# Another order of one attention and feed-forward program on one Trainium2 core: transposes ahead of scores, layer-norm pieces and copies at other heads

## The chip, the cores and the metric

The kernel runs on one core of a Trainium2 chip. TensorE (PE) multiplies and transposes, VectorE (DVE), ScalarE (ACT) and GpSimd (POOL) do the elementwise work, and SyncE (SP) issues every DMA. The metric is the device time of one execution in microseconds (us), lower is better.

## The reference, cut to what matters

```python
# 8 sequences, S = 512 tokens, D = 256, H = 16 heads of DH = 64, fp32
h = (x - mu) * rsqrt(var + eps) * ln_scale + ln_bias
c_q, c_kv = h @ w_down_q.T, h @ w_down_kv.T              # rank 128
q, k, v = c_q @ w_up_q.T, c_kv @ w_up_k.T, c_kv @ w_up_v.T
q, k = rope(q), rope(k)
attn = softmax(q @ k.T / 8)                              # per head, 512 x 512
x = layernorm(x + (concat_heads(attn @ v) @ w_out.T + x))
h = silu(x @ w1.T * s1) * (x @ w2.T * s2)                # ternary weights
h = gelu(h @ h1.T * sh1); h = gelu(h @ h2.T * sh2)
x = layernorm(x + h @ w3.T * s3)
```

## The kernel before, in words

There are two stages. The attention stage takes the eight sequences one after another and ends, per sequence, with rows that have been normalised twice. The network stage then runs the feed-forward part. No barrier stands between them: each engine runs its attention program and goes on to its network program, and only semaphores hold it.

Each engine's attention program is a prologue and eight bodies (`seqs`): `body(0, first=True)`, a hardware loop over sequences 1 to 6, and `body(7, last=True)`. A body has 16 heads. The four engines run unsynchronised, each in its own written order. Values that need fp32 accuracy are split into two parts (hi and lo), so every product is two or three matmuls.

What a head h does:

- `scores` (L589) writes ps_s for head **h+1** in two pairs of token tiles, S0 and S1, four matmuls each. DVE's `maxes` (L802) and ACT's `exps` (L688) turn each pair into `ex`. All four tiles of `ex` of a head must be there before its first transpose (wait in `transposes`, kt = 0). The next S0 needs only the first pair of exps.
- `transposes` T0 to T3 (L602) turn `ex` of head h into one of two buffers of ps_t; ACT copies it (`pt_his`, L697) and DVE subtracts the copy to get the low part (`pt_los`, L808). T2 waits for the low part of T0, T3 for that of T1.
- `values` V0 to V3 (L615, L616) multiply with v. V(k) waits for the low part of T(k); V0 also waits for ACT's copy of the head before (`copy_pv`, L704 and L705) out of ps_v.

Between these fixed steps stand numbered places (0 to 10 on PE, 0 to 7 on ACT, 0 to 6 on DVE). The tables `PE_PLACES`, `ACT_PLACES` and `DVE_PLACES` say what each engine does at each place of each head. The names in them:

- `("qk", w, e, g)`: a piece of q (w = 0) or k (w = 1), half e, of head group g (four heads). PE L550, copied by ACT to `rq` (L739).
- `("hi", w, g)`: ACT's copy (L717) of the rotated q or k to `hl`. POOL stands on both sides of it: it multiplies `rq` by cos and sin (L375, L376) and combines (L381, L382) before, and writes the low part of `hl` after (`rope_los`, L392). Then SP spreads `hl` over q_st or k_st with 16 DMAs (`moves`, L411 and L414). There is one `hl`, so the next `hi` waits until those DMAs have landed.
- `("v", t, half)` (L541, L728, L858), `("hT", d)` (L527), `("c", i)` (L532): the pieces of v, of the transposed norm and of the two down projections. `("rb", p)` (L557, L865): the softmax denominators of head pair p, multiplied on DVE with `ua`, for which POOL's `add_parts(p)` (L971) must be done. `("out", half, t)` (L563): output projection, added into `xr`.
- DVE alone: `("rinv", p)`, `("ln", 1 or 2, i)` (piece i of six of a layer norm, four instructions each, all at L170; the last one rewrites `xn` or `xr`) and `("look", i)` (L942; ORs the bits of a chunk of the network weights, from which a flag is made that chooses between two forms of the network).

All pieces of PE outside the heads share one bank, ps_m: a piece starts only when the engine that empties the piece before it has done so (`misc`).

In the last body, pieces of "the next sequence" fall away. `IN_LAST` puts others in their place: `("x", 0)` (L568) in place of `("v", 0, 0)`, and `("x", 1)` in place of `("v", 1, 0)`, which transpose the first sequence's rows for the network out of `xf`. SP loads `xf` in `load_network` (L462), which stands after `moves(b, 1, 3)` in its program.

```python
PE  head: 0 S0 1 T0 2 T1 3 S1 4 T2 5 V0 6 V1 7 T3 8 V2 9 V3 10
ACT head: 0 copy_pv 1 hi0 2 hi1 3 exps0 4 hi2 5 hi3 6 exps1 7
DVE head: 0 max0 lo0 2 lo1 3 max1 4 lo2 5 lo3 6
```

(digits are places, hi and lo are `pt_his` and `pt_los`)

Of the kernel before, what the change touches and what calls it, by code (L numbers as in the profile page):

```python
# [1346 lines left out]
```

## Time and profile before

| what | us |
|---|---|
| median of three runs | 1870.92 (1869.51 to 1874.4) |
| the profiled execution | 1876.09 |
| its span (first to last instruction) | 1874.3 |
| PE busy, of the span | 1732.6 (92%) |
| DVE, ACT, POOL busy | 1209.8 (65%), 1232.2 (66%), 699.3 (37%) |
| first body begins (SP's first L471) | 88.2 |
| network stage begins on PE | 1202.3 |

The profiled execution lies 5.2 us above the median of the runs; its rows are used for durations, and a difference worked out from them is set against the median. The page says how much of the span each engine was busy; whether a change in the order of one stage is worth anything is read from the waits in that stage. Busy times of matmuls overlap (eight products of an `out` piece are shown as 1.89 us in the timeline and take 1.73), so PE's own pace is taken from starts.

### The profile page before, as it was taken

Reading aid. Unit: us, or ns where it says so; the run is one execution under the profiler, and the core shown is the slowest. Engines: PE = TensorE matmul, PEld = TensorE weight load, DVE = VectorE, ACT = ScalarE, POOL = GpSimd, SP = SyncE. Lnnn points to the kernel's source line nnn. Section 1 sums busy time; section 2 is a strip of 40 time slices with the busy share of each in tenths; the row PEclk is TensorE's granted clock in tenths of the full one; section 3 lists DMA queues with packets and bytes.
Section 4 is the critical chain, followed back from the end, with each engine's and each line's share of the span. In section 5 each row is a group of like instructions: output and inputs, shape, how many; then the busy total and the mean of one; then the engine's idle time right before and its main releaser. Section 6 shows DMA issues by size and latency. Waiting matters only on the chain.

```text
span 1874.3 us, 28843 instructions
## 1 busy us (share of the span) xinstructions
PE 1732.6 (92%) x8513; PEld 1385.8 (74%) x8513; DVE 1209.8 (65%) x2087; ACT 1232.2 (66%) x2497; POOL 699.3 (37%) x498
## 2 busy tenths in 40 slices
PE   3489989999999999999999997999999999999997
PEld 1367867777777777776776875888888888888886
DVE  4378789789789789789789778633342424334242
ACT  1379878878888888888878887634443544445342
POOL 0266656666666666666666662000000000000000
PEclk9889999999999999999999999999999999999999
DMA  3454544554554554544544545500000000000000
GB/s 123 105 113 99 134 111 107 136 125 107 143 116 109 144 112 112 146 107 115 148 102 114 143 98 144 242 17 0 23 1 23 22 0 22 0 22 3 20 12 13
DMA packets 72323, 160.93 MB, mean 86 GB/s; under 512 B 18576, under 2 KB 32144, under 8 KB 70544
## 3 DMA queue, kind: packets, MB, share of 16 engines
q1 hardware_dynamic: 72208, 159.74, 33.0%
q8 instruction: 31, 0.51, 0.1%
q14 instruction: 84, 0.69, 0.1%
HBM read 50.61 MB, written 19.92 MB: 38 GB/s over the span
## 4 chain that ended last, share of the span: by engine, by line
PE 55%; POOL 12%; issue 12%; DVE 11%; SPq 4%; ACT 3%; DMA 2%; DVEq 0%; POOLq 0%; ACTq 0%
PE bank L1108 31%; PE ps_s L589 5%; PE ps_t L602 4%; PE bank_y L1108 3%; DVE pt_lo L808 3%; POOL hl L392 3%; PE ps_v L615 3%; POOL rm L376 3%; SPq L411 3%; PE ps_v L616 2%; PE ps_m L550 2%; PE ps_m L563 2%; DVE negmax L802 2%; POOL ua L971 2%; POOL rm L375 2%
## 5 line engine op out<-in xcount | busy, mean ns | idle before, releaser
L808 DVE TENSOR_TENSOR pt_lo<-ps_t,pt_hi 128x512 fp32r<-128x512 f32 x512 | 337.0, 684 | 56.3 <-ACT pt_hi L697 54.6
L688 ACT ACTIVATE ex<-ps_s,negmax 128x512 f32<-128x512 f32 x512 | 348.8, 695 | 35.5 <-DVE negmax L802 34.8
L802 DVE TENSOR_REDUCE negmax<-ps_s 128x2 f32<-128x1024 f32 x256 | 311.2, 1216 | 78.4 <-PE ps_s L589 67.6
L697 ACT ACTIVATE pt_hi<-ps_t 128x512 fp32r<-128x512 f32 x512 | 293.4, 600 | 61.1 <-PE ps_t L602 47.4
L602 PE MATMUL ps_t<-ident,ex 128*128 128x128 f32 x2048 | 294.6, 274 | 21.3 <-DVE pt_lo L808 20.9
L602 PEld LDWEIGHTS ps_t<-ident,ex 128*128 128x128 f32 x2048 | 246.9, 141 | 80.6 <-DVE pt_lo L808 33.4
L589 PE MATMUL ps_s<-k_st,q_st 128*128 128x512 f32 x1024 | 295.1, 411 | 4.1 <-DMA k_st<-hl 4.1
L615 PE MATMUL ps_v<-pt_hi,v_st 128*128 128x512 f32 x512 | 238.8, 466 | 39.3 <-DVE pt_lo L808 37.4
L1214 ACT ACTIVATE whole<-bank,sc 128x512 f32<-128x512 f32 x128 | 88.1, 688 | 249.7 <-PE bank L1108 249.6
L1108 PE MATMUL bank<-act_b,w_r 128*128 128x512 f32 x1024 | 233.4, 389 | 0.0
L1108 PE MATMUL bank<-act_a,w_r 128*128 128x512 f32 x1024 | 233.4, 389 | 0.0
L392 POOL TENSOR_TENSOR hl<-rm,hl 128x1024 fp32r<-128x1024 f32 x61 | 145.5, 2385 | 204.7 <-ACT hl L717 204.7
L1108 PEld LDWEIGHTS bank<-act_a,w_r 128*128 128x128 f32 x1024 | 192.2, 188 | 39.9
L1108 PEld LDWEIGHTS bank<-act_b,w_r 128*128 128x128 f32 x1024 | 192.2, 188 | 39.9
L589 PEld LDWEIGHTS ps_s<-k_st,q_st 128*128 128x128 f32 x1024 | 188.4, 193 | 40.6 <-issue 4.8
L375 POOL TENSOR_TENSOR rm<-rq,cs 128x512 f32<-128x512 f32 x122 | 161.2, 1321 | 152.5 <-DVE hl L392 75.5
L1241 DVE TENSOR_TENSOR act_a<-whole,act_a 128x512 fp32r<-128x512 f32 x128 | 88.1, 688 | 188.6 <-ACT act_a L1193 187.8
L616 PE MATMUL ps_v<-pt_lo,v_st 128*128 128x512 f32 x512 | 203.9, 398 | 0.0
L615 PEld LDWEIGHTS ps_v<-pt_hi,v_st 128*128 128x128 f32 x512 | 97.1, 190 | 92.7 <-DVE pt_lo L808 81.6
L376 POOL TENSOR_TENSOR rm<-rq,cs 128x512 f32<-128x512 f32 x122 | 162.6, 1333 | 0.0
L971 POOL TENSOR_TENSOR ua<-ua,ub 128x512 f32<-128x512 f32 x64 | 82.3, 1286 | 142.9 <-ACT ub L705 142.9
L1241 DVE TENSOR_TENSOR act_b<-whole,act_b 128x512 fp32r<-128x512 f32 x64 | 43.5, 691 | 136.0 <-ACT act_b L1193 136.0
(106 smaller groups left out, 2482.6 us busy)
## 6 DMA issues: line engine op xcount, KB each, us to landing
k_st<-hl SPq DMA_DIRECT2D x512, 128.0 KB, 2.4
q_st<-hl SPq DMA_DIRECT2D x512, 64.0 KB, 2.0
w_dram<-wf SPq DMA_DIRECT2D x8, 1408.0 KB, 6.4
xn<-wf SPq DMA_DIRECT2D x16, 512.0 KB, 3.9
...
```

Source lines behind the costliest of these rows:

```text
L375: ops.tensor_tensor(rm[:, 2 * e, :], rq[:, e, :], (cos, sin)[e], ALU.mult)
L376: ops.tensor_tensor(rm[:, 2 * e + 1, :], rq[:, e, :], (sin, cos)[e], ALU.mult).then_inc(rope_mul, 1)
L392: ops.tensor_tensor(hl[:, :, 1, :], rm[:, 0:2, :], hl[:, :, 0, :].bitcast(F32), ALU.subtract).then_inc(rope_lo, 1)
L589: ins = nc.tensor.matmul(ps_s[:, t, :], q_st[:, slot, t * P:(t + 1) * P], k_st[:, slot, part, :], start=part == 0, stop=part == 1)
L602: ins = nc.tensor.transpose(ps_t[:, kt % 2, t * P:(t + 1) * P], ex[:, h % 2, t, kt * P:(kt + 1) * P], ident[:])
L615: nc.tensor.matmul(ps_v[:], v_st[:, kt, h, :], pt_hi[:, kt % 2, :], start=kt == 0, stop=False)
L616: nc.tensor.matmul(ps_v[:], v_st[:, kt, h, :], pt_lo[:, kt % 2, :], start=False, stop=kt == TT - 1).then_inc(pv_done, 1)
L688: nc.scalar.activation(ex[:, h % 2, t, :], ps_s[:, t, :], ACT.Exp, bias=negmax[:, h % 2, t:t + 1], accum_out=rsum[:, h, t:t + 1]).then_inc ...
L697: nc.scalar.activation(pt_hi[:, kt % 2, :], ps_t[:, kt % 2, :], ACT.Copy).then_inc(pt_hi_done, 1)
L802: nc.vector.tensor_reduce(negmax[:, h % 2, 2 * pair:2 * pair + 2], ps_s[:, 2 * pair:2 * pair + 2, :], AX.X, ALU.max, negate=True).then_inc ...
L808: nc.vector.tensor_tensor(pt_lo[:, kt % 2, :], ps_t[:, kt % 2, :], pt_hi[:, kt % 2, :].bitcast(F32), ALU.subtract).then_inc(pt_lo_done, 1)
L1108: ins = nc.tensor.matmul(dst, w, xp, start=k + part == 0, stop=k + part == k_tiles)
```

## The change

The fixed steps of a head stand in another order, and so does almost every row of the three tables:

```python
PE  head: T0 1 S0 2 T1 3 S1 4 T2 5 V0 6 T3 V1 8 V2 9 V3 10
ACT head: 0 hi0 1 copy_pv 2 hi1 3 exps0 4 hi2 5 hi3 exps1 7
DVE head: 0 lo0 1 max0 2 lo1 3 max1 4 lo2 5 lo3 6
```

The diff, with the tables cut to the rows that are spoken of:

```diff
 PE_PLACES = [
...
-    {3: [('out', 1, 1)], 6: [('rb', 0)], 8: [('out', 1, 2)], 10: [('qk', 1, 1, 2)]},
-    {4: [('qk', 0, 0, 3)], 8: [('out', 1, 3)], 10: [('hT', 0)]},
...
-    {4: [('qk', 0, 0, 0)], 7: [('rb', 3)], 9: [('qk', 0, 1, 0)]},
-    {4: [('qk', 1, 0, 0)], 8: [('v', 0, 0)]},
...
+    {5: [('out', 1, 1)], 8: [('out', 1, 2)]},
+    {1: [('rb', 0)], 3: [('hT', 0)], 6: [('qk', 0, 0, 3)], 8: [('qk', 0, 1, 3)]},
...
+    {3: [('qk', 0, 0, 0)], 5: [('v', 0, 0)], 8: [('rb', 3), ('qk', 0, 1, 0)]},
+    {8: [('out', 0, 0)]},
...
 ACT_PLACES = [
...
-    {0: [('c', 0)], 2: [('v', 2, 1)], 4: [('v', 3, 1)], 7: [('hi', 1, 3)]},
-    {0: [('c', 1)], 4: [('qk', 0, 0, 0)], 7: [('qk', 0, 1, 0)]},
...
-    {0: [('v', 0, 0)], 4: [('hi', 0, 0)], 7: [('qk', 1, 1, 0)]},
...
+    {},
+    {0: [('c', 1)], 2: [('hi', 1, 3), ('qk', 0, 0, 0)], 3: [('v', 0, 0)]},
...
+    {0: [('hi', 0, 0)], 3: [('qk', 1, 0, 0)]},
...
 DVE_PLACES = [
...
-    {0: [('ln', 1, 4), ('rinv', 1)], 3: [('ln', 1, 5)], 6: [('out', 1, 3)]},
...
-    {0: [('rinv', 2), ('ln', 2, 2), ('hT', 1)], 3: [('rb', 2)], 6: [('ln', 2, 3)]},
...
+    {1: [('ln', 1, 5)], 3: [('out', 1, 1)]},
...
+    {0: [('ln', 2, 2), ('ln', 2, 3), ('ln', 2, 4), ('v', 3, 1)], 3: [('rb', 2)]},
...
+    {0: [('ln', 2, 5), ('c', 1)], 3: [('v', 0, 0)], 4: [('rb', 3)]},
...
+    {0: [('look', 1)], 4: [('rb', 5)], 6: [('v', 1, 0)]},
...
+    {0: [('out', 0, 3), ('look', 2)], 2: [('v', 2, 0)], 5: [('rb', 6)]},
+    {6: [('rinv', 7), ('v', 3, 0)]},
 ]
-IN_LAST = {("v", 0, 0): ("x", 0), ("v", 1, 0): ("x", 1), ("v", 2, 0): ("low",), ("v", 3, 0): ("flag",)}
+IN_LAST = {("v", 0, 0): ("x", 0), ("v", 1, 0): ("x", 1), ("v", 3, 0): ("flag",)}
 
@@ sync, body
                 moves(b, 0, 3)
+                if not first:
+                    store_x1(b - 1)
                 load_look(b, 0, last)
+                if not first:
+
+                    sp.wait_ge(x1_stored, 16 * b)
+                    load_xr(b)
                 moves(b, 1, 3)
                 if last:
                     load_network()
-                if not first:
-                    store_x1(b - 1)
                 load_look(b, 1, last)
@@ tensor, body
                 for h in range(H):
-                    place(h, 0)
+                    transposes(b, h, 0)
+                    place(h, 1)
                     next_scores(h, 0)
-                    place(h, 1)
-                    transposes(b, h, 0)
...
                     place(h, 6)
+                    transposes(b, h, 3)
                     values(b, h, 1)
-                    place(h, 7)
-                    transposes(b, h, 3)
                     place(h, 8)
@@ vector, look: the mask and the maximum of the low bits, before at ('low',), now in the last look
+                    if last and i == len(CHECKS) - 1:
+
+                        dve.wait_ge(chunk_seen, LOOKS * NB + 1)
+                        nc.vector.tensor_scalar(low_bits[:], low_bits[:], LO_MASK, None,
+                                                ALU.bitwise_and).then_inc(flag_steps, 1)
+                        dve.wait_ge(flag_steps, 1)
+
+                        dve.wait_ge(done["c"], 2 * NB)
+                        nc.vector.tensor_reduce(low[:], low_bits[:], AX.X, ALU.max).then_inc(flag_steps, 1)
@@ gpsimd, body (one of several such swaps of add_parts and rope_los)
                 combine(pool, nc.gpsimd, b, 0, 3)
+                add_parts(b, 2)
                 rope_los(pool, nc.gpsimd, b, 0, 3)
-                add_parts(b, 2)
```

Three places, as the built programs have them. First DVE at the start of the loop's body (head 0), before:

```order
L349 UNCONDITIONAL_BRANCH
L349 ISA
L802 TENSOR_REDUCE negmax<-ps_s 128x2
L807 ISA
L808 TENSOR_TENSOR pt_lo<-ps_t,pt_hi 128x512
L807 REGISTER_ALU
L808 TENSOR_TENSOR pt_lo<-ps_t,pt_hi 128x512
L840 ISA
L865 TENSOR_TENSOR at<-ps_m,ua 128x512
L801 REGISTER_ALU
L802 TENSOR_REDUCE negmax<-ps_s 128x2
```

and now (L798 is the old L802, L804 the old L808, L844 the old L858, L851 the old L865):

```order
L844 TENSOR_TENSOR v_st<-ps_m,v_st 128x8x64
L349 UNCONDITIONAL_BRANCH
L349 ISA
L804 TENSOR_TENSOR pt_lo<-ps_t,pt_hi 128x512
L797 ISA
L798 TENSOR_REDUCE negmax<-ps_s 128x2
L803 REGISTER_ALU
L804 TENSOR_TENSOR pt_lo<-ps_t,pt_hi 128x512
L797 REGISTER_ALU
L798 TENSOR_REDUCE negmax<-ps_s 128x2
L826 ISA
L851 TENSOR_TENSOR at<-ps_m,ua 128x512
```

The first low part stands ahead of the first maximum, and the last thing ahead of the loop's branch is now the low part of v.

Second, PE in the last body around `("x", 0)` (L568). Before, it stands in head 9, between T3 and V2:

```order
L589 MATMUL ps_s<-k_st,q_st 128x512 x4
L602 MATMUL ps_t<-ident,ex 128x128 x8
L589 MATMUL ps_s<-k_st,q_st 128x512 x4
L602 MATMUL ps_t<-ident,ex 128x128 x4
L615 MATMUL ps_v<-pt_hi,v_st 128x512
L616 MATMUL ps_v<-pt_lo,v_st 128x512
L615 MATMUL ps_v<-pt_hi,v_st 128x512
L616 MATMUL ps_v<-pt_lo,v_st 128x512
L602 MATMUL ps_t<-ident,ex 128x128 x4
L568 MATMUL ps_m<-ident,xf 128x128 x4
```

and now in head 8, behind T2 and ahead of V0:

```order
L602 MATMUL ps_t<-ident,ex 128x128 x4
L589 MATMUL ps_s<-k_st,q_st 128x512 x4
L602 MATMUL ps_t<-ident,ex 128x128 x4
L589 MATMUL ps_s<-k_st,q_st 128x512 x4
L602 MATMUL ps_t<-ident,ex 128x128 x4
L568 MATMUL ps_m<-ident,xf 128x128 x4
L615 MATMUL ps_v<-pt_hi,v_st 128x512
L616 MATMUL ps_v<-pt_lo,v_st 128x512
```

It moved up by a head and by half a head's steps.

Third, ACT in the last body at the same place, head 8. Now `("hi", 1, 3)` (L714, the old L717) stands inside head 8 behind `copy_pv`, and ACT's copy of `("x", 0)` (L730, the old L733) two instructions later; before, L717 stood at the end of head 7, ahead of `copy_pv`:

```order
L694 ACTIVATE pt_hi<-ps_t 128x512
L701 ACTIVATE ua<-ps_v 64x512
L702 ACTIVATE ub<-ps_v 64x512
L714 ACTIVATE hl<-rm 128x2x512
L694 ACTIVATE pt_hi<-ps_t 128x512
L730 ACTIVATE xT<-ps_m 128x512
L685 ACTIVATE ex,rsum<-ps_s,negmax 128x512 x2
```

What SP's queue holds between the two, `moves(b, 1, 3)` and then the load of `xf`, stands as before.

## Rows read from the trace of the kernel before

**Rows 1.** --windows: us, busy of each engine, TensorE clock; a loop body and the last body.

```profile
508.92:648.33 139.41, 131.23 (x698) 103.61 (x697) 120.17 (x196) 118.01 (x259) 91.15 (x64) 1.00 0.50 123
1067.50:1202.30 134.80, 119.12 (x636) 95.16 (x634) 103.80 (x167) 106.48 (x233) 52.21 (x37) 0.97 0.48 136
```

**Rows 2.** Waits of PE in that loop body: us in total, times, longest.

```profile
PE ps_v L615 <- DVE pt_lo L808: 3.0, 3, 1.8
PE ps_t L602 <- DVE pt_lo L808: 2.1, 3, 1.3
PE ps_m L541 <- DVE c_lo L852: 1.7, 1, 1.7
```

**Rows 3.** Chain that ended last, same body: start us, us each piece took.

```profile
517.45 0.92 PE ps_s L589 x4
518.37 0.44 PE ps_t L602 x4
518.81 0.70 PE ps_m L550 x3
...
527.28 1.73 PE ps_m L563 x8
...
579.03 1.98 PE ps_m L532 x4
```

**Rows 4.** --lines of the same body: busy us, mean ns, idle before.

```profile
L688 ACT ACTIVATE ex<-ps_s,negmax 128x512 f32<-128x512 f32 x64 | 43.6, 695 | 4.1 <-DVE negmax L802 4.0
L808 DVE TENSOR_TENSOR pt_lo<-ps_t,pt_hi 128x512 fp32r<-128x512 f32 x64 | 42.1, 683 | 5.1 <-ACT pt_hi L697 5.0
L802 DVE TENSOR_REDUCE negmax<-ps_s 128x2 f32<-128x1024 f32 x32 | 38.9, 1215 | 8.0 <-PE ps_s L589 5.2 <-issue 2.6
L697 ACT ACTIVATE pt_hi<-ps_t 128x512 fp32r<-128x512 f32 x65 | 37.3, 601 | 5.8 <-PE ps_t L602 4.4 <-PE ps_v L616 0.8
...
L392 POOL TENSOR_TENSOR hl<-rm,hl 128x1024 fp32r<-128x1024 f32 x8 | 19.1, 2385 | 26.6 <-ACT hl L717 26.6
...
L971 POOL TENSOR_TENSOR ua<-ua,ub 128x512 f32<-128x512 f32 x8 | 10.3, 1287 | 11.3 <-ACT ub L705 11.3
```

**Rows 5.** Timeline at the loop's branch (end of one body, start of the next).

```profile
507.71 0.59 ACT L704 ACTIVATE ua<-ps_v 64x512 f32<-64x512 f32 x1 [1.32 <-PE ps_v L616]
...
509.65 1.23 DVE L802 TENSOR_REDUCE negmax<-ps_s 128x2 f32<-128x1024 f32 x1 [2.65 <-issue]
...
511.53 0.66 PE L602 MATMUL ps_t<-ident,ex 128*128 128x128 f32 x4 [1.32 <-DVE pt_lo L808]
```

**Rows 6.** Timeline: last piece of the first and of the second norm, and POOL.

```profile
540.09 3.71 DVE L170 TENSOR_SCALAR xn<-xn,ln_mv,ln_y 128x256 f32<-128x256 f32 x4
540.76 1.28 POOL L381 TENSOR_TENSOR rm<-rm 128x512 f32<-128x512 f32 x1
...
596.25 1.37 DVE L170 TENSOR_SCALAR xr<-xr,ln_mv,ln_y 128x256 f32<-128x256 f32 x4
```

**Rows 7.** Page, DMA issues: count, size, us from issue to landing.

```profile
k_st<-hl SPq DMA_DIRECT2D x512, 128.0 KB, 2.4
```

**Rows 8.** Timeline of the first body: ACT waits for a landing.

```profile
89.64 1.06 ACT L717 ACTIVATE hl<-rm 128x1024 fp32r<-128x1024 f32 x1 [6.70 <-DMA q_st<-hl]
```

**Rows 9.** Timeline of the last body, heads 8 and 9: ACT, SP, PE.

```profile
1137.38 1.07 ACT L717 ACTIVATE hl<-rm 128x1024 fp32r<-128x1024 f32 x1
...
1140.94 10.29 SPq L414 DMA_DIRECT2D k_st<-hl  x16
...
1151.29 0.57 SPq L462 DMA_DIRECT2D xf<-x_dram  x1
...
1154.97 0.73 PE L568 MATMUL ps_m<-ident,xf 128*128 128x128 f32 x4 [4.12 <-DMA xf<-x_dram]
...
1155.92 0.63 PE L616 MATMUL ps_v<-pt_lo,v_st 128*128 128x512 f32 x1
```

**Rows 10.** Timeline at the end of the last body: flag on DVE.

```profile
1198.55 0.14 DVE L836 TENSOR_SCALAR general<-low 1x1 int32<-1x1 f32 x1
```

More of the change, by code:

```diff
@@ L72 @@
 PE_PLACES = [
[16 rows of a table removed]
+    {3: [('qk', 0, 0, 2)], 6: [('rb', 7)], 8: [('out', 1, 0)], 9: [('qk', 0, 1, 2)]},
+    {2: [('v', 0, 1)], 6: [('qk', 1, 0, 2)], 9: [('qk', 1, 1, 2)]},
+    {5: [('out', 1, 1)], 8: [('out', 1, 2)]},
[6 rows of a table added]
+    {8: [('out', 0, 0)]},
[3 rows of a table added]
+    {6: [('out', 0, 2)], 8: [('out', 0, 3)]},
+    {2: [('v', 2, 0)], 5: [('qk', 1, 0, 1)], 8: [('rb', 6)], 9: [('qk', 1, 1, 1)]},
+    {8: [('v', 3, 0)]},
 ]
 ACT_PLACES = [
[16 rows of a table removed]
[7 rows of a table added]
+    {},
[5 rows of a table added]
+    {},
+    {0: [('hi', 0, 1)], 2: [('v', 2, 0)], 4: [('qk', 1, 0, 1)], 7: [('qk', 1, 1, 1)]},
+    {7: [('v', 3, 0)]},
 ]
 DVE_PLACES = [
[12 rows of a table removed]
-    {0: [('rinv', 5)], 3: [('rb', 5)], 6: [('look', 2)]},
-    {0: [('out', 0, 0)], 3: [('v', 2, 0)], 6: [('out', 0, 1), ('rinv', 6)]},
-    {3: [('rb', 6)], 6: [('out', 0, 2)]},
-    {3: [('v', 3, 0)], 6: [('rinv', 7), ('out', 0, 3)]},
[9 rows of a table added]
+    {0: [('rinv', 4)], 6: [('out', 0, 0), ('look', 0)]},
+    {4: [('rb', 4)]},
+    {3: [('rinv', 5)], 6: [('out', 0, 1)]},
+    {0: [('look', 1)], 4: [('rb', 5)], 6: [('v', 1, 0)]},
+    {4: [('out', 0, 2)], 6: [('rinv', 6)]},
+    {0: [('out', 0, 3), ('look', 2)], 2: [('v', 2, 0)], 5: [('rb', 6)]},
+    {6: [('rinv', 7), ('v', 3, 0)]},
 ]
@@ L489, in body @@
                 load_look(b, 2, last)
-                if not first:
-                    sp.wait_ge(x1_stored, 16 * b)
-                    load_xr(b)
                 if not last:
@@ L639, in place @@
                     for key, of in keys(PE_PLACES, h, i, first, last):
-                        if key[0] != "low":
-                            misc(b + of, key)
+                        misc(b + of, key)
                 def next_scores(h, pair):
@@ L775, in body @@
                     place(h, 0)
+                    pt_his(b, h, 0)
+                    place(h, 1)
                     copy_prev(h)
-                    place(h, 1)
-                    pt_his(b, h, 0)
                     place(h, 2)
@@ L786, in body @@
                     pt_his(b, h, 3)
-                    place(h, 6)
                     next_exps(h, 1)
@@ L821, in misc @@
                 what = key[0]
-                if what == "low":
-                    dve.wait_ge(chunk_seen, LOOKS * NB + 1)
-                    nc.vector.tensor_scalar(low_bits[:], low_bits[:], LO_MASK, None,
-                                            ALU.bitwise_and).then_inc(flag_steps, 1)
-                    dve.wait_ge(flag_steps, 1)
-                    dve.wait_ge(done["c"], 2 * NB)
-                    nc.vector.tensor_reduce(low[:], low_bits[:], AX.X, ALU.max).then_inc(flag_steps, 1)
-                    return
                 if what == "flag":
@@ L944, in look @@
                                                 ALU.bitwise_or).then_inc(chunk_seen, 1)
+                    if last and i == len(CHECKS) - 1:
[5 more added lines that the diff above has]
+                        nc.vector.tensor_reduce(low[:], low_bits[:], AX.X, ALU.max).then_inc(flag_steps, 1)
                 for h in range(H):
                     place(h, 0)
+                    pt_los(b, h, 0)
+                    place(h, 1)
                     next_maxes(h, 0)
[L949 removed]
                     place(h, 2)
@@ L1010, in body @@
                     combine(pool, nc.gpsimd, b + 1, 0, 0)
-                add_parts(b, 4)
                 if not last:
                     rope_los(pool, nc.gpsimd, b + 1, 0, 0)
+                add_parts(b, 4)
                 if not last:
@@ L1019, in body @@
                     combine(pool, nc.gpsimd, b + 1, 1, 0)
-                add_parts(b, 5)
                 if not last:
                     rope_los(pool, nc.gpsimd, b + 1, 1, 0)
+                add_parts(b, 5)
                 if not last:
@@ L1028, in body @@
                     combine(pool, nc.gpsimd, b + 1, 0, 1)
-                add_parts(b, 6)
                 if not last:
                     rope_los(pool, nc.gpsimd, b + 1, 0, 1)
+                add_parts(b, 6)
                 if not last:
```

3 lines of the change are left out of this document (1 added, 2 removed), and 58 rows, old and new, of tables (ACT_PLACES, DVE_PLACES, PE_PLACES).

## The prediction

> **What bounds the kernel now.** The change touches the attention stage alone, so I read first the busy times by stretch [rows 1]: in a body of the loop, 139.4 us long, PE is busy 131, DVE 120, ACT 118 and POOL 91. No engine leaves much room, and PE's busy time counts overlapping matmuls. PE's real work comes from the chain, where a piece's length is its own pace [rows 3]: a score pair 0.92 us (so 0.23 a matmul), a transposed tile 0.44, a q, k or v piece 0.70, an output piece 1.73, the two c pieces 1.98. A head's fixed steps are 2 × 0.92 + 4 × 0.44 + 8 × 0.23 = 5.4 to 5.5 us. A body has 16 heads and 24 pieces of 0.70, 8 of 1.73, ten of 0.44 (rb, hT) and the c pieces: 87.4 + 16.8 + 13.8 + 4.4 + 2.0 = 124.5. The order can't change this sum. What it can change is the rest, some 14.9 us per body, of which the list of waits names 7 in three groups, nearly all for DVE [rows 2]; the remainder is restarts and waits too short to be listed.
>
> **How a head runs in either order.** From the durations [rows 4] (ex 0.70, low part 0.68, maximum of a pair 1.22, ACT's copy 0.60; about 0.2 from a matmul's end to its reader, an estimate from the starts in the timeline, and less than 0.1 between the others) I followed a head without pieces. Before: S0, maximum, low parts 0 and 1, second maximum, exps, low parts 2 and 3, V3: 6.9 us. After: T0 now waits for all exps of its head, low part 0 comes 1 us earlier, low part 1 and the second maximum do not, and exps1 ends the head: 7.2. Both exceed PE's 5.5, so about 1.5 us of pieces is free in a head, and the moved score pair costs about 0.2 us in thin heads and nothing in full ones. T3 ahead of V1 changes nothing: both wait for low part 1, and ACT's copy of T3 needs V1 done anyway.
>
> **The loop's body, head by head.** I walked all 16 heads of the new tables in the same way. What PE loses in each, against its own work (for before, the distance from one S0 to the next on PE's timeline less the head's work):
>
> - Heads 15 and 0, around the loop's branch. Before, DVE starts 2.65 us after its last instruction and T2 stands 1.3 us for a low part [rows 5]; the two heads lose 2.0 together. In the new order the low part of v stands last, and it waits for ACT, which copies v behind its last exps; DVE comes back about 3.7 us after those exps. Low part 0 is now first, which spares T2 the 1.2 us of a maximum, but the whole head hangs on it: rb 7, piece 0 of the norm (1.4) and output piece stand on DVE behind one another. I get 7.25 + 11.6 us for 6.2 + 9.1 of work: 3.5 lost.
> - Where DVE's last norm piece falls on a busy POOL, four instructions take 3.71 us; where POOL is idle, 1.37 [rows 6]. The first costs PE 1.8 us in head 3, and the piece ahead of c_lo costs 1.7 in head 7 [rows 2]. Put at heads 2 and 6, both find POOL waiting for `hi`. Heads 2 to 4 and 7 lose 1.8 instead of 6.7.
> - Head 6 begins with three norm pieces and v ahead of low part 0: 1.3 lost, before 0.8.
> - Head 8: `hi(1,3)` is now inside it. POOL's low part (2.39) and `add_parts(3)` (1.29) follow [rows 4], until 7.2 us into the head; DVE stands at rb 3 for it with low part 2 behind. 1.8 lost, before 0.5.
> - Head 10: `hi(0,0)` must wait for the landing of k. From `hi` to the next: 1.07 + 2.39 [rows 4], 16 DMAs issued in about 10 us, the last landing 2.4 us after its issue [rows 7], 15.4 in all. That such a wait stops ACT the first body shows: 6.70 us before L717 [rows 8]. The new places leave 14.3 between the two: 1.1 of wait, 1.3 lost in the head, before 0.9.
> - Head 12: `look(1)` stands at the head's start beside POOL's low part: 1.2 lost (0.5 if it goes first, 2.0 if not), before none.
> - The other heads (1, 5, 9, 11, 13, 14): 2.5 lost, before 3.5.
>
> Sum after: 3.5 + 1.8 + 1.3 + 1.8 + 1.3 + 1.2 + 2.5 = 13.4, before 14.4 (by the same count; the 0.5 to 14.9 is rounding of PE's pace). **Each body gains 1.0 us**, with an uncertainty of 2.5 a body: the waits that I add are each right to some tenths, but there are 16 heads. Eight bodies: −8 us (−28 to +12).
>
> On the norm pieces the Trainium skill has a rule ("SBUF — State Buffer", section on the two separate sides): DVE and GpSimd share a port pair as an exclusive lock, held for a whole instruction, so the other fully blocks. The trace agrees: 3.71 against 1.37 us for the same four instructions [rows 6]. If their length were fixed instead, a moved piece would keep its wait and the body would be some 2 us slower.
>
> **The last body, once.** Before, `("x", 0)` stands in head 9; PE waits 4.12 us there for `xf` [rows 9]. The load's start is set by a chain: L717 at 1137.38, POOL, 16 DMAs of `moves(7,1,3)` from 1140.94 over 10.29 us, load at 1151.29, PE at 1154.97, so 17.6 us from `hi(1,3)` to `("x", 0)` [rows 9]. SP's order there is as before. But `hi(1,3)` starts now 2.4 us into head 8 and `("x", 0)` is due 3.5 us into it: PE would stand until 2.4 + 17.6 = 20.0, a stall of **16.5 us where 4.1 was**: +12.4. ACT's and DVE's parts of the piece stand ahead of exps0 and of the second maximum, so nothing runs on beside it. After such a wait matmuls go at half pace for a while (0.43 us from start to start, as 1155.92 [rows 9] and the row after it), before as after, so it is not counted twice. The mask and maximum for the flag (1.1 us on DVE) now open head 14: +0.8. The flag itself is made behind low part 3 of head 15, where before it was ready at 1198.7 [rows 10], 3.6 us before the network's first matmul (1202.3); PE reads it between V3 and the network. Bounds 0.4 (only DVE's part) and 3.6 us (what hid it); I take 1.2, near the lower, as PE went over without a gap. The first body and the prologue: 0; its wait for the landing [rows 8] is the same.
>
> **Sum.** −8 + 12.4 + 0.8 + 1.2 = +6.4 on the profiled execution (1876.1), less what the stall gives: POOL and SP catch up in head 9 and 10, where `hi` isn't wanted any more, about −1, and thinner heads in the last body, about −1. **+4.4.** The median of the runs is 1870.9, so about **1875**. Differences under 0.3% (5.6 us) can't be told from none in this kernel.
>
> **The rivals.**
>
> 1. *The bodies gain more* (3 to 5 us each). For: the three largest waits, 5.6 us per body [rows 2], do vanish, and my walk adds waits of tenths in each head, perhaps too many. Against: DVE and ACT have less than 20 us of idle time each, so work displaced returns elsewhere. Everything else comes to +12.4 (4.4 + 8). Eight times −4 with it: −20, 1851; at −3: 1859.
> 2. *Slower: DVE's return from the branch takes the place of the norm's waits.* Head 0 has low part 0, rb 7, norm piece, output and low parts 2 and 3 in one DVE line starting only 3.7 us in. If v's low part comes 1 us later than I have it, or heads 8, 10 and 12 cost 1 us more each, the body is slower by 1 to 2 us: +8 to +16, with the +12.4 of the rest 1891 to 1899. It decides from 0 gain a body on: 1883.
> 3. *The stall in the last body isn't there* (something loads `xf` or frees SP earlier than the chain says). Nothing in the order speaks for it. Then −8 + 0.8 + 1.2 − 1: 1864.
>
> **How the numbers follow.** My case (within −5 to +10) has 0.45: 0.30 of it within 5.6 us, 0.15 above. Rival 1: 0.22, of which 0.20 faster. Rival 2: 0.26, of which 0.25 slower. Rival 3: 0.07, faster. Together faster 0.27, same 0.33, slower 0.40. Cases of both signs share most of the chance; my case alone spans 1866 to 1881. The range 1860 to 1889 takes in rival 1 at 3 us a body and rival 2 at half a microsecond a body lost, and leaves two in ten out.
>
> **What would show it.** Right: in the last body PE's longest wait is about 16 us before L568 for `xf`; from body to body of the loop some 138 us; the 3.7 us at L170 on `xn` shrinks to about 1.5; the waits of PE for c_lo are gone; PE's largest wait in a loop body is for the low part in head 0, and DVE's idle time "issue" stays at some 2.6. ACT waits about 1 us before the copy to `hl` in head 10. Wrong: no long wait before L568, or a body under 136 or over 140 us.

## The result, and the profile after

The changed kernel takes 1884.87 us (median of 4 runs, 1883.58 to 1885.92), the kernel before 1872.1 beside it: a ratio of 1.0068, 95% interval 1.0051 to 1.0086. It is slower by 12.8 us, where +4 was forecast. The profiled executions have spans of 1884.1 and 1874.3 us. Line numbers have moved: pt_lo is L804 now (L808 before), the maxima L798 (L802), pt_hi L694 (L697), `hi` L714 (L717), `at` L851 (L865), the network's matmuls L1104 (L1108).

The page's busy times of the changed kernel, for the whole span:

```profile
PE 1741.7 (92%) x8513; PEld 1375.4 (73%) x8513; DVE 1150.1 (61%) x2087; ACT 1237.8 (66%) x2497; POOL 691.9 (37%) x498
```

The same two stretches as in [rows 1] (windows: length, busy of PE, PEld, DVE, ACT, POOL, clock, DMA share, GB/s), from the last value product of one body to that of the next:

```profile
499.50:638.70 139.20, 131.92 (x698) 101.99 (x696) 111.22 (x197) 118.87 (x260) 90.19 (x64) 1.00 0.50 123
1059.30:1209.00 149.70, 121.33 (x646) 94.05 (x646) 102.65 (x167) 107.92 (x238) 52.28 (x37) 0.94 0.43 121
```

DVE is busy 9 us less in a loop body, for the same work, and yet this body is no shorter. So something took back what the new places gave. Added up over the eight bodies (from the start of the last low-part product of head 15 to the next one's; the first body from that product of its head 0), they take 1108.2 us before and 1115.1 after: the first seven together 6.3 less, the last 13.1 more. The other 2.9 us of the 9.8 between the spans lie behind them. Of the 6.3 us, the first two bodies gave 6.9; the next five, which stand behind the loop's branch, gave nothing (699.3 us before, 699.9 after). The medians of the runs lie 3 us further apart than these two profiled executions.

How a loop body's 16 heads divide, read off PE's timeline at the same product of each head (body 3 of 0 to 7):

```
head       0     1    2     3     4    5    6    7     8     9    10   11   12   13   14   15   sum
before   10.4   8.1  10.6  10.8  7.6  8.1  8.4  10.9   7.8  7.4  7.5  8.1  8.4  8.4  8.3  8.6  139.4
after    14.1   8.1   9.1   8.3  8.5  8.2  9.4   7.3  10.2  7.3  8.1  7.9  7.9  9.0  8.8  7.0  139.2
```

Head 0 alone is 3.7 us longer (14.1 to 15.6 us in bodies 2 to 6), heads 2, 3 and 7 are 7.6 shorter, and heads 4, 6 and 8 together 4.3 longer. The waits of PE in that body, which answer to [rows 2]:

```profile
PE ps_t L602 <- DVE pt_lo L804: 3.4, 2, 3.3
PE ps_m L550 <- DVE at L851: 1.5, 2, 1.1
PE ps_m L563 <- DVE at L851: 0.7, 1, 0.7
```

The wait for c_lo is gone, and so is most of that of the value products; one wait of 3.3 us stands for them. The timeline at the loop's branch, as [rows 5]:

```profile
637.54 0.59 SPq L471 DMA_DIRECT2D w_dram<-wf  x1
...
638.44 0.40 SPq L418 DMA_DIRECT2D xn<-x  x1
...
639.38 0.69 DVE L844 TENSOR_TENSOR v_st<-ps_m,v_st 128x512 fp32r<-128x512 f32 x1 [0.53 <-ACT v_st L725]
...
645.17 0.69 DVE L804 TENSOR_TENSOR pt_lo<-ps_t,pt_hi 128x512 fp32r<-128x512 f32 x1 [5.10 <-issue]
...
645.92 1.12 PE L602 MATMUL ps_t<-ident,ex 128*128 128x128 f32 x4 [3.43 <-DVE pt_lo L804]
```

DVE comes back 5.10 us after its last instruction of the body, where it took 2.65 [rows 5], and its first instruction is now the low part for which T2 waits. That is not all that the wait costs. Windows of one microsecond behind it show PE busy all the time, at a granted clock of 0.50, so 1.2 GHz of the 2.4:

```profile
649.00:650.00 1.00, 1.00 (x5) 0.90 (x4) 1.00 (x3) 0.00 (x0) 0.09 (x1) 0.50 0.90 201
650.00:651.00 1.00, 1.00 (x4) 0.81 (x3) 1.00 (x4) 0.46 (x1) 0.00 (x0) 0.50 0.90 197
651.00:652.00 1.00, 1.00 (x5) 0.81 (x5) 0.37 (x1) 1.00 (x4) 0.00 (x0) 0.79 1.06 225
```

In the kernel before, the six microseconds behind the branch (511.5 to 517.5) ran at 1.00. What else happens while DVE is away is in the transfers from 638 to 646 us (queue, packets, MB, share of 16 engines; then issue to landing):

```profile
q1 hardware_dynamic: 672, 1.97, 70.6%
q14 instruction: 4, 0.03, 1.4%
...
w_dram<-wf SPq DMA_DIRECT2D x1, 1408.0 KB, 7.1
xn<-x SPq DMA_DIRECT2D x1, 512.0 KB, 7.5
```

The profile counts packets of an instruction queue (q14) among the transfers. Between DVE's last instruction of the body, which ends at 640.07, and its next one none of them starts for 3.0 us; the last ones ahead of DVE's start come at 643.0 to 643.5. Windows 640 to 643 and 643 to 643.5:

```profile
q1 hardware_dynamic: 118, 1.20, 96.6%
...
q1 hardware_dynamic: 133, 0.13, 76.4%
q14 instruction: 2, 0.02, 9.3%
```

The trace doesn't say which engine such a packet is for. That these carry the code that DVE waits for is an inference, from the fact that DVE's start follows them by 1.7 to 2.1 us in all five branches of this kernel and by 1.1 to 1.5 in the kernel before. SP had the copy of 1.4 MB and the load of `xn` out at 637.5 and 638.4, before DVE's last instruction of the body. In the kernel before, SP issued that copy at 508.92, as it was still at its moves until then; the data queue was about half busy (49.8% from 507 to 508.5), and the instruction packets ran from 506 to 508.2, the last of them 1.1 us after DVE's last instruction. The Trainium skill ("Advanced Engine Details and Errata", section "Control Flow Timing") puts a compare-and-branch at some 108 ns; here DVE, where it passes the loop's branch, stands still for 2.3 to 2.9 us in the kernel before and for 4.9 to 5.3 in the changed one, so the stall is not the branch instruction. The loop runs sequences 1 to 6, so there are five such branches, ahead of bodies 2 to 6. Body 1 and the last body have no such restart; in body 1 DVE waits 2.19 us for `xn` instead, whose load stands behind the copy.

The last body, which answers to [rows 9]:

```profile
1130.98 1.06 ACT L714 ACTIVATE hl<-rm 128x1024 fp32r<-128x1024 f32 x1 [0.78 <-DMA q_st<-hl]
...
1134.49 5.61 SPq L414 DMA_DIRECT2D k_st<-hl  x9
...
1144.83 0.58 SPq L462 DMA_DIRECT2D xf<-x_dram  x1
...
1148.71 1.09 PE L568 MATMUL ps_m<-ident,xf 128*128 128x128 f32 x4 [17.63 <-DMA xf<-x_dram]
1149.84 0.60 ACT L730 ACTIVATE xT<-ps_m 128x512 fp32r<-128x512 f32 x1 [17.18 <-PE ps_m L568]
```

From `hi(1,3)` to the transpose of `x` it is 17.7 us, as before; only the transpose is now due 17.6 us before that. And the end, where the flag stands between attention and network ([rows 10] before):

```profile
1209.43 0.14 DVE L822 TENSOR_SCALAR general<-low 1x1 int32<-1x1 f32 x1
1210.74 3.35 PE L1104 MATMUL bank<-xT,w_r 128*128 128x512 f32 x8 [1.31 <-issue]
```

PE stood 1.3 us for the flag, and the first eight matmuls of the network took 3.35 us, 2.07 before: the granted clock was 0.57 in that stretch, 1.00 before. Together these are most of the 2.9 us.

The norm's last pieces, at 3.71 and 1.37 us before [rows 6], both find POOL waiting:

```profile
523.96 1.37 DVE L170 TENSOR_SCALAR xn<-xn,ln_mv,ln_y 128x256 f32<-128x256 f32 x4
...
571.96 1.37 DVE L170 TENSOR_SCALAR xr<-xr,ln_mv,ln_y 128x256 f32<-128x256 f32 x4
```

### The profile page after: what moved, and what is told of

The parts are those of the page before. It is cut to its first block, busy times and chain, and to the rows that moved or that the text cites. A ratio compares the mean times of both kernels' runs of the same rounds, so it can differ in the third digit from the quotient of the medians.

```text
span 1884.1 us, 28831 instructions
## 1 busy us (share of the span) xinstructions
PE 1741.7 (92%) x8513; PEld 1375.4 (73%) x8513; DVE 1150.1 (61%) x2087; ACT 1237.8 (66%) x2497; POOL 691.9 (37%) x498
## 4 chain that ended last, share of the span: by engine, by line
PE 55%; issue 15%; POOL 11%; SPq 8%; DVE 5%; ACT 4%; DMA 3%; ACTq 0%; DVEq 0%; POOLq 0%
PE bank L1104 31%; SPq L414 5%; PE ps_t L602 4%; PE ps_s L589 4%; PE ps_m L563 3%; PE bank_y L1104 3%; POOL rm L376 3%; PE ps_v L615 3%; POOL hl L392 3%; SPq L411 3%; POOL rm L375 2%; PE ps_m L550 2%; PE ps_v L616 2%; POOL rm L381 2%; POOL rm L382 2%
## 5 line engine op out<-in xcount | busy, mean ns | idle before, releaser
L804 DVE TENSOR_TENSOR pt_lo<-ps_t,pt_hi 128x512 fp32r<-128x512 f32 x512 | 343.8, 684 | 166.2 <-ACT pt_hi L694 137.4
L694 ACT ACTIVATE pt_hi<-ps_t 128x512 fp32r<-128x512 f32 x512 | 299.6, 599 | 99.8 <-PE ps_t L602 67.3
L602 PE MATMUL ps_t<-ident,ex 128*128 128x128 f32 x2048 | 315.0, 277 | 22.4 <-DVE pt_lo L804 22.3
L798 DVE TENSOR_REDUCE negmax<-ps_s 128x2 f32<-128x1024 f32 x256 | 310.7, 1214 | 6.7 <-PE ps_s L589 6.7
L589 PE MATMUL ps_s<-k_st,q_st 128*128 128x512 f32 x1024 | 300.8, 416 | 4.0 <-DMA k_st<-hl 4.0
L615 PE MATMUL ps_v<-pt_hi,v_st 128*128 128x512 f32 x512 | 245.6, 480 | 23.4 <-DVE pt_lo L804 21.5
L1104 PE MATMUL bank<-act_b,w_r 128*128 128x512 f32 x1024 | 233.5, 389 | 0.0
L1104 PE MATMUL bank<-act_a,w_r 128*128 128x512 f32 x1024 | 233.4, 389 | 0.0
L1104 PEld LDWEIGHTS bank<-act_a,w_r 128*128 128x128 f32 x1024 | 192.2, 188 | 39.9
L1104 PEld LDWEIGHTS bank<-act_b,w_r 128*128 128x128 f32 x1024 | 192.2, 188 | 39.9
L375 POOL TENSOR_TENSOR rm<-rq,cs 128x512 f32<-128x512 f32 x122 | 158.1, 1296 | 129.5 <-DVE hl L392 74.3
L589 PEld LDWEIGHTS ps_s<-k_st,q_st 128*128 128x128 f32 x1024 | 177.9, 191 | 30.3 <-issue 4.7
L376 POOL TENSOR_TENSOR rm<-rq,cs 128x512 f32<-128x512 f32 x122 | 157.5, 1291 | 0.0
```

What stands on the lines that cost most here:

```text
L375: ops.tensor_tensor(rm[:, 2 * e, :], rq[:, e, :], (cos, sin)[e], ALU.mult)
L376: ops.tensor_tensor(rm[:, 2 * e + 1, :], rq[:, e, :], (sin, cos)[e], ALU.mult).then_inc(rope_mul, 1)
L589: ins = nc.tensor.matmul(ps_s[:, t, :], q_st[:, slot, t * P:(t + 1) * P], k_st[:, slot, part, :], start=part == 0, stop=part == 1)
L602: ins = nc.tensor.transpose(ps_t[:, kt % 2, t * P:(t + 1) * P], ex[:, h % 2, t, kt * P:(kt + 1) * P], ident[:])
L615: nc.tensor.matmul(ps_v[:], v_st[:, kt, h, :], pt_hi[:, kt % 2, :], start=kt == 0, stop=False)
L694: nc.scalar.activation(pt_hi[:, kt % 2, :], ps_t[:, kt % 2, :], ACT.Copy).then_inc(pt_hi_done, 1)
```

## The experiments

The kernel before, run beside each group, took 1874.0 us (runs 1 to 4), 1873.9 (5, 6, 8, 9) and 1875.1 (7, 10, 11), and 1872.1 beside the changed kernel. Each ratio is taken against the kernel before of the same group. A difference between runs of two groups, and every one against the changed kernel, can be off by 2 or 3 us.

**1. The copy behind the moves** (1872.34 us). SP's copy of the weights goes behind the first sixteen moves of the body, a dozen microseconds later.

```
 def body(b, first=False, last=False):
-    sp.dma_start(w_copy_v[b], wf_v[b]).then_inc(w_copied, 16)
     ...
     moves(b, 1, 1)
+    sp.dma_start(w_copy_v[b], wf_v[b]).then_inc(w_copied, 16)
```

> The changed kernel with SP's weight copy (L471, 1.4 MB) moved from the start of a body to behind moves(b, 1, 1). Theory (the code that DVE needs behind the loop's branch is fetched by DMA and stood behind this copy): DVE's idle time 'issue' at the branch falls from 5.1 to 2.5 to 3.5 us, PE's wait for low part 0 in head 0 from 3.4 to about 1, and the kernel is 10 to 16 us faster than the changed one (1869 to 1875). Rival (DVE restarts late because its last instruction now waits for ACT, or because of the code's position): the 5.1 stays and so does the time, 1885 within 2 us.

Measured: 0.999 of the kernel before [0.9978, 1.0001], so 12.5 us less than the changed kernel. The timeline at the branch:

```profile
637.86 0.69 DVE L804 TENSOR_TENSOR pt_lo<-ps_t,pt_hi 128x512 fp32r<-128x512 f32 x1 [2.90 <-ACT pt_hi L694]
...
638.61 0.66 PE L602 MATMUL ps_t<-ident,ex 128*128 128x128 f32 x4 [1.23 <-DVE pt_lo L804]
```

DVE is back after 2.9 us, PE waits 1.23, and the clock stays at 1.00 behind it. Head 0 takes 12.1 to 12.4 us in bodies 3 to 6 where it took 14.1 to 15.6, a loop body 137.4. Nothing was taken out of DVE's line; the place of one transfer made the difference. The restart is 2.9 to 3.2 us in four of the five branches, and the instruction packets come 0.9 to 1.3 us after DVE's last instruction in them. In the fifth (body 2), where the load of `xn` runs into them, they come 1.8 to 2.0 us after it and the restart is 4.14.

**2. The two x pieces one place later** (1868.29 us).

```
-IN_LAST = {("v", 0, 0): ("x", 0), ("v", 1, 0): ("x", 1), ("v", 3, 0): ("flag",)}
+IN_LAST = {("v", 1, 0): ("x", 0), ("v", 2, 0): ("x", 1), ("v", 3, 0): ("flag",)}
```

> The changed kernel with the two transposes for the network at the places of v(1,0) and v(2,0) (heads 12 and 14) in the last body instead of v(0,0) and v(1,0). Theory (PE's wait of 17.6 us for xf is in nobody's shadow): it vanishes, head 8 of the last body falls from 28.0 to 9 to 10 us, time 15 to 19 us under the changed kernel (1866 to 1870). Rival (the stall hides other late work, which then shows, such as POOL or the landing of k for head 12): a gain of under 10 us.

Measured: 0.9973 [0.9959, 0.9987], 16.6 us less than the changed kernel. The last body, in its windows:

```profile
1057.90:1192.70 134.80, 120.64 (x646) 93.82 (x645) 102.79 (x167) 107.95 (x238) 52.33 (x37) 0.99 0.47 134
```

It takes 134.8 us instead of 149.7, and no wait for `xf` is left. Head 0 of bodies 2 to 6 keeps its 14.7 to 16.1 us.

**3. Both mends** (1855.72 us).

> Both edits of the two runs before in one kernel. If the two causes are independent, their gains add: 25 to 35 us under the changed kernel, 1850 to 1860, which is also 12 to 20 us under the kernel before. If either rival holds, 1866 or more.

Measured: 0.9906 [0.9885, 0.9927]. The two gains add (12.5 + 16.6 = 29.1; measured 29.15). This is what the new order is worth without the two: 18 us faster than before. Its bodies take 137.2 to 138.1 us from body 2 to 6, 139.2 to 141.1 before.

**4. In the kernel before, one norm piece alone** (1855.74 us). The four instructions of 3.71 us [rows 6] go from head 3 place 3 to place 0.

```
-    {0: [('ln', 1, 4), ('rinv', 1)], 3: [('ln', 1, 5)], 6: [('out', 1, 3)]},
+    {0: [('ln', 1, 4), ('ln', 1, 5), ('rinv', 1)], 6: [('out', 1, 3)]},
```

> The kernel before with one entry of DVE's table moved: the last piece of the first norm from place 3 to place 0 of head 3. Theory (these four instructions take 3.71 us only because POOL is at work beside them; in the new place POOL waits for rq): 1.4 to 2.0 us for the four, PE's wait of 1.8 us in head 3 gone, 1.5 to 2 us per body in seven bodies, time 10 to 14 us under the kernel before (1858 to 1862). Rival (the length is their own, or the maximum that they now stand ahead of is as critical as the low part): 3.7 us again and no gain, or one of under 3 us.

Measured: 0.9906 [0.9881, 0.9931], more than forecast, and as much as the whole new order with both mends. The piece, in its timeline:

```profile
665.69 1.38 DVE L170 TENSOR_SCALAR xn<-xn,ln_mv,ln_y 128x256 f32<-128x256 f32 x4
```

Head 3 goes from 10.8 to 8.7 us, a loop body from 139.4 to 137.1. Seven bodies at 2.1 us make 14.7 of the 18.3. The rest comes mostly from body 0 and from head 4 of body 6 (9.0 to 7.6) and of the last body (11.2 to 8.4); in the last, ACT's wait for a landing (3.00 us) was not there in this execution, and heads 9 and 10 gave part of it back.

**5. The converse of 1, in the kernel before** (1889.96 us). The copy comes early, three quarters through the last sixteen moves of the body ahead.

```
 for j in range(GH):
     ...
+    if copy and j == 2:
+        sp.dma_start(w_copy_v[b], wf_v[b]).then_inc(w_copied, 16)
 ...
-    sp.dma_start(w_copy_v[b], wf_v[b]).then_inc(w_copied, 16)
+    if first:
+        sp.dma_start(w_copy_v[b], wf_v[b]).then_inc(w_copied, 16)
 ...
-    moves(b + 1, 0, 1)
+    moves(b + 1, 0, 1, copy=True)
```

> The kernel before, with SyncE's copy of the 1.4 MB of weights moved from the head of a body to the end of the one before it, three quarters through the last sixteen moves, so that it is under way when VectorE passes the loop's branch. Nothing else moves. Theory (behind the branch VectorE's code comes by DMA, and queues behind the bulk copy): VectorE's idle time at the branch goes from 2.5-2.7 us to about 5 us in the 7 bodies that have a branch ahead of them or most of them, head 0 of a body goes from about 10.3 to 12 or 13 us, and the kernel takes 10 to 17 us longer, 1884 to 1891. Rival (the longer restart in the changed kernel was made by its own order of work around the branch, not by the copy): VectorE's restart stays under 3 us and the time within 3 us of the kernel before.

Measured: 1.0088 [1.0058, 1.0117], 16 us slower. Its transfers and its DVE at the branch:

```profile
508.90 0.61 SPq L417 DMA_DIRECT2D w_dram<-wf  x1
```

```profile
509.59 0.41 DVE L874 SCALAR_TENSOR_TENSOR xr<-xr,ps_m 128x256 f32<-128x256 f32 x1
514.01 1.23 DVE L805 TENSOR_REDUCE negmax<-ps_s 128x2 f32<-128x1024 f32 x1 [4.00 <-issue]
```

```profile
515.90:518.90 3.00, 2.85 (x11) 2.04 (x12) 2.26 (x3) 2.29 (x6) 1.04 (x1) 0.80 0.47 132
518.90:521.90 3.00, 3.00 (x12) 2.55 (x11) 1.38 (x2) 2.46 (x7) 2.86 (x3) 0.63 0.13 27
```

The old order of all engines, and the restart takes 4.00 us instead of 2.65 (4.00 to 4.15 in four of the five branches, with the instruction packets 2.1 to 2.2 us after DVE's last instruction instead of 0.4 to 1.6); the clock falls to 0.63 behind it, where the changed kernel had 0.50; head 0 takes 11.5 to 14.5 us in bodies 1 to 7 where it took 8.6 to 10.6. So the long restart belongs to the copy's moment and not to the order of work around the branch. In the fifth branch SP issued the copy at 366.29, as DVE ended its last instruction (366.26); an instruction packet came 0.5 us later, and the restart was 2.62 us.

Not all of the 16 us is the restart. The queue's moves behind the copy land 5.1 to 6.2 us after their issue instead of 2, and in bodies 1, 2 and 7 ACT waits for them in head 0, for 3.1, 3.5 and 2.3 us. Body 2 is the one with the restart of 2.62:

```profile
375.04 1.06 ACT L720 ACTIVATE hl<-rm 128x1024 fp32r<-128x1024 f32 x1 [3.46 <-DMA q_st<-hl]
```

In bodies 3 to 6, where the restart is 4.0 to 4.15, no such wait is there; these four are 10 us longer in all. In the changed kernel bodies 2 to 6 have no such wait in head 0 either.

**6. The order inside a head alone, with the tables as before** (1910.7 us).

```
     place(h, 0)
-    next_scores(h, 0)
-    place(h, 1)
     transposes(b, h, 0)
+    place(h, 1)
+    next_scores(h, 0)
     ...
+    transposes(b, h, 3)
     values(b, h, 1)
     place(h, 7)
-    transposes(b, h, 3)
```

(and in the same way pt_his ahead of copy_prev, pt_los ahead of next_maxes)

> The kernel before with its tables of places as they are, and only the fixed order inside a head as in the change: transposes ahead of the next scores and the fourth transposes ahead of the second value product on TensorE, pt_lo ahead of the maxima on VectorE, pt_hi ahead of the copy of the previous head's sums on ScalarE. Theory (the order inside a head is worth little by itself; what the change gained came from where the norm pieces and looks stand): within 10 us of the kernel before, heads of a steady body within 0.5 us of what they were except where a place now meets another neighbour. Rival (the order inside a head is what shortened heads 2, 3 and 7 of a body): those three heads together lose 4 us or more in each body and the time falls by 20 us or more.

Measured: 1.02 [1.0167, 1.0233], 37 us slower, which neither the theory nor the rival had. A loop body and its waits:

```profile
520.80:665.20 144.40, 132.53 (x697) 101.61 (x696) 121.61 (x198) 118.28 (x258) 91.42 (x64) 1.00 0.48 119
```

```profile
ACT pt_hi L697 <- PE ps_t L602: 10.8, 14, 2.7
```

```profile
DVE pt_lo L808 <- ACT pt_hi L697: 13.0, 19, 2.3
```

Before, these two waits were 4.4 and 5.0 us in a body [rows 4]. A head now opens with T0, ACT's copy, DVE's low part and T2, one behind the other, and every piece that the old tables put among them is on the path: head 2 takes 12.0 us instead of 10.6, and seven others 0.3 to 0.7 more.

**7. The converse: the new tables, both mends, the old order inside a head** (1929.97 us).

```
 for h in range(H):
-    transposes(b, h, 0)
-    place(h, 1)
+    place(h, 0)
     next_scores(h, 0)
+    place(h, 1)
+    transposes(b, h, 0)
```

(and so on for T3 and on the other two engines)

> The changed kernel with both mends (1855.72 us) and its tables, but with the fixed order inside a head as before the change on TensorE, VectorE and ScalarE. Theory (order and tables fit each other: the order alone made the kernel before 37 us slower): heads lose 0.3 to 0.6 us here as well, 1875 to 1900. Rival (the new order is a cost of its own that the tables only carry): the tables are better off without it, 1850 or less.

Measured: 1.0298 [1.0275, 1.0321], so 55 us slower than the kernel before, 74 over the run with both mends, and 30 above the upper end of what was expected.

```profile
525.40:671.70 146.30, 133.15 (x698) 102.96 (x696) 114.91 (x197) 118.79 (x260) 90.11 (x64) 1.00 0.48 117
```

Of the 8.9 us that a body has gained over run 3, heads 2 to 6 hold 8.4. Neither half of the change works alone. Against the kernel before it is +37 for the order, +55 for the tables (with both mends), and −18 for the two together (with both mends).

**8. Two more pieces moved in the changed kernel with both mends** (1879.1 us). `hi(1,3)` on ACT from head 8 place 2 to place 0, and the norm's first piece in head 0 from ahead of the output's sum to behind it.

```
-    {0: [('c', 1)], 2: [('hi', 1, 3), ('qk', 0, 0, 0)], 3: [('v', 0, 0)]},
+    {0: [('c', 1), ('hi', 1, 3)], 2: [('qk', 0, 0, 0)], 3: [('v', 0, 0)]},
...
-    {4: [('rb', 7), ('ln', 1, 0)], 5: [('out', 1, 0)], 6: [('ln', 1, 1)]},
+    {4: [('rb', 7)], 5: [('out', 1, 0)], 6: [('ln', 1, 0), ('ln', 1, 1)]},
```

> The changed kernel with both mends (copy behind the moves, x pieces a head later), and two pieces moved: the high part of group 3's keys on ScalarE from head 8 place 2 to head 8 place 0, and the first norm piece of VectorE in head 0 from ahead of the output projection's sum to behind it. Theory: head 8 of a steady body was held by ScalarE (10.2 us) and goes to 9.5 or so, heads 0 and 1 together lose 1 us; 8 bodies give 10 to 14 us, 1842 to 1846. Rival (those heads are held by something else, as the wait of a projection piece for VectorE's product): head 8 stays over 10 us, and the time stays within 4 us of 1856.

Measured: 1.0024 [1.0011, 1.0038], 23 us slower than without the two moves, and wrong on both counts. Head 1 goes from 8.1 to 10.8 us. DVE's timeline there, and POOL's:

```profile
514.82 0.69 DVE L170 TENSOR_SCALAR ln_ve<-ln_mv 128x4 f32<-128x4 f32 x1
515.55 1.21 DVE L170 TENSOR_SCALAR ln_vh<-ln_ve 128x4 f32<-128x4 f32 x1
516.68 0.15 DVE L170 TENSOR_SCALAR ln_y<-ln_ve 128x4 int32<-128x4 int32 x1
516.87 1.23 DVE L170 TENSOR_TENSOR ln_t<-ln_y 128x4 f32<-128x4 f32 x1
```

```profile
514.19 1.30 POOL L375 TENSOR_TENSOR rm<-rq,cs 128x512 f32<-128x512 f32 x1 [2.58 <-ACT rq L736]
515.45 1.28 POOL L376 TENSOR_TENSOR rm<-rq,cs 128x512 f32<-128x512 f32 x1
516.81 1.27 POOL L381 TENSOR_TENSOR rm<-rm 128x512 f32<-128x512 f32 x1
```

Instructions of four numbers a partition, 0.16 us elsewhere, end with POOL's operations: moved back by 1.4 us, they met a rotation that they had passed before. And `hi` in head 8 now waits for the landing of moves with ACT's whole line behind it; the head goes from 10.2 to 11.3 us:

```profile
ACT hl L714 <- DMA q_st<-hl: 1.9, 1, 1.9
```

**9. In the kernel before, three norm pieces moved** (1866.31 us): that of run 4, the one ahead of it from head 2 place 5, and one of the second norm from head 6 place 6 to head 7 place 4.

> The kernel before with three norm pieces moved on VectorE alone, to where GpSimd is idle: the scaling piece of the first norm (as in the run with that one alone, which took 1855.74), the piece ahead of it from head 2 place 5 to head 3 place 0, and piece 3 of the second norm from head 6 place 6 to head 7 place 4. Theory (small VectorE operations stretch to GpSimd's whole operation when both run: 1.19, 1.22, 1.12 us for four numbers a partition): head 2 goes from 10.6 to about 9.0 us, head 7 from 10.9 to about 8.7 us in each body, so some 3.5 us in each of 8 bodies on top: 1825 to 1832. Rival (those heads are long for another reason): under 1 us in each body, 1848 or more.

Measured: 0.9956 [0.9942, 0.9969], and 10.6 us slower than run 4. Heads 2 and 7 do shorten, by 1.1 and 1.2 us, but head 3 goes from 8.7 to 13.0 in bodies 2, 3 and 5 and to 11.3 in 1, 4 and 6, so the gain that was expected did not come, and not for the rival's reason:

```profile
534.99 2.44 DVE L170 TENSOR_SCALAR xn<-xn,ln_mv,ln_y 128x256 f32<-128x256 f32 x4
...
537.58 1.28 DVE L817 COPY rinv_b<-rinv 128x512 f32<-128x512 f32 x1
```

```profile
535.99 1.30 POOL L375 TENSOR_TENSOR rm<-rq,cs 128x512 f32<-128x512 f32 x1 [2.75 <-ACT rq L739]
```

The scaling piece meets POOL again: with head 2 shorter and one more piece ahead of it in head 3, the two come to the same moment, and the copy of rinv (0.43 otherwise) with them.

**10. The same, with the scaling piece at head 3 place 6**, where DVE was idle for 1.6 us and POOL waited (1844.6 us).

```
-    {0: [('ln', 1, 3), ('ln', 1, 4), ('ln', 1, 5), ('rinv', 1)], 6: [('out', 1, 3)]},
+    {0: [('ln', 1, 3), ('ln', 1, 4), ('rinv', 1)], 6: [('ln', 1, 5), ('out', 1, 3)]},
```

> The kernel of the run with three moved norm pieces (1866.31 us), with one of them put elsewhere: the scaling of xn leaves head 3 place 0, where its four operations took 2.44 us again because GpSimd's rotation now began at the same moment (535.99 us), for head 3 place 6, ahead of the sum of the output projection for which VectorE stood idle for 1.6 us, and where GpSimd waits. Theory (what decides is whether GpSimd is inside an operation at that moment): the four operations take 1.4 us together, the copy of rinv in head 3 is back at 0.43 us, head 3 goes from 13.0 us to 9 or less, head 2 stays at 9.5 and head 7 at 9.8, a body takes about 135 us, the kernel 1834 to 1842. Rival (the heads only pass their length on to each other, since something else paces a body): bodies of 137 us as in the best runs so far, 1853 to 1858.

Measured: 0.9845 [0.9822, 0.9868]. A loop body and the piece:

```profile
494.40:629.80 135.40, 131.14 (x698) 103.67 (x697) 114.43 (x197) 118.06 (x258) 91.26 (x64) 1.00 0.52 127
```

```profile
529.81 1.37 DVE L170 TENSOR_SCALAR xn<-xn,ln_mv,ln_y 128x256 f32<-128x256 f32 x4
```

Body and heads came out as forecast (135.4 us; heads 2, 3, 7 at 9.5, 8.5, 9.7), the total 3 us over the forecast's upper end. Three norm pieces in the old order, and it takes 40 us less than the changed kernel.

**11. That kernel with the x pieces a place later** (1842.82 us), the flag's mask behind the last look.

> The same as the run beside it, with the two pieces of the network's first input moved in the last body from the places of v(0,0) and v(1,0) to those of v(1,0) and v(2,0), and the mask of the flag put behind the last look as in the change. Theory: the wait of 4 to 5 us in head 9 of the last body goes, and with it 3 to 5 us of the time: 1830 to 1838. Rival (the network's start is held by another wait that takes its place, as the flag): within 1.5 us of the run beside it.

Measured: 0.982 [0.9792, 0.9848], 1.8 us less than run 10, with intervals that overlap. Head 9 of the last body does go from 11.2 to 7.3 us, but in the profiled execution head 4 takes 11.3 instead of 8.3, behind a wait of ACT for a landing (3.04 us), and body 0 is 3.7 longer. Such waits come and go between executions of one order, so this gain is likely but not shown.

## Why the prediction missed

The sign of the last body's term and of the bodies' was right, the range held, and the time came out 10 us over the forecast's centre. In the prediction's terms, on the profiled executions: the first seven bodies −6.3 for −7, the last body +13.1 for some +10, the stretch behind it +2.9 for +1.2; the other 3 us are the medians against these executions. By its own steps:

- **Heads 15 and 0: the step that failed.** "DVE comes back about 3.7 us after those exps" rested on a restart of 2.65 us, taken from the kernel before as if it were the branch's own. It depends on what the DMA engines have to do then. With SP early, it was 5.10; head 0 took 14.1 to 15.6 us instead of 11.6, partly by the clock that fell behind the wait. Runs 1 and 5 show it both ways: the copy's place alone is worth 12.5 us here and 16 there, of which part is late landings (run 5). With the copy later, head 0 takes 12.1 to 12.4 us, half a microsecond over the walk. The diff did not touch this copy, and the prediction never asked where SP would be: SP's column was followed only in the last body. The prediction's own signs said so: DVE's idle time "issue" was to stay at some 2.6 us, and a body over 140 us was to show it wrong; bodies 2, 4 and 5 took 140.1, 140.7 and 140.2.
- **The norm pieces: right.** Both last pieces take 1.37 us; the waits for c_lo and in head 3 are gone. Against PE's own work, counted as in the prediction (33.0 us before, 31.6 after), heads 2, 3, 4 and 7 lost 6.9 us and lose 1.6 now; 6.7 and 1.8 were said. (The 1.98 us of [rows 3] is one c piece and not both: its four matmuls start 0.43 us apart, so the two take some 2.9 us, before as after.) That the length depends on POOL and not on the piece, as the Trainium skill ("SBUF — State Buffer", section "SBUF: two separate sides") has it, the runs 4, 8, 9 and 10 confirm from both sides: 1.38, 2.44 and 1.37 us for the same four instructions by where they stand.
- **Heads 8, 10, 12 and the others: nearly right.** Counted in the same way head 8 loses 2.1 us (1.8 said), head 10 0.8 (1.3), head 12 0.5 (1.2, with 0.5 as its lower end). ACT's wait for the landing of k is there in head 10 (0.9 to 1.0 us in bodies 2 to 6 for 1.1 said, 2.1 at the longest). Without the copy's mishap a steady body gives 2.0 us and not 1.0; the first two bodies give more (run 3: 4.1 and 6.3).
- **The bodies' sum.** −7 us was forecast for the seven bodies ahead of the last, and −6.3 was measured, but that is luck, as errors cancel. In the loop body shown, heads outside 0 and 15 gained 2.3 us instead of the 2.5 of the prediction's count (12.4 less 9.9), and head 0 gave it back, so bodies 2 to 6 gained nothing where 5 was forecast; the first two bodies gained 6.9 where 2 was. Had only the total been compared, this step would have looked right.
- **The last body: right.** A wait of 17.6 us for 16.5 foretold, and run 2 gives 16.6 us back.
- **The flag: mis-sized.** Forecast 1.2 us; the wait was 1.3, and matmuls at the lower clock behind it cost another 1.3. Run 3 has the same wait (1.34) with the eight matmuls at 2.08 us, so the wait alone does not bring the clock down; why the clock fell in one and not in the other is open.
- **The rivals.** The second one ("DVE's return from the branch takes the place of the norm's waits") named the right place with the wrong reason: no low part of v came later, DVE's restart did. Its condition "from 0 gain a body on: 1883" is what was measured in bodies 2 to 6 (from 1.3 us gained to 1.4 lost, none in the mean), and the time was 1884.9.

What stays open: which waits make the loss of the tables with the old order (run 7); the share of the clock in head 0's loss, which no run held apart; what the load of `xn` behind the copy adds to the restart, as no run moved it; and for which engine each instruction packet was.
